# Down product of each pair of token tiles with seven block products instead of eight, all behind the last gate and up, and codes read over 128 partitions

## The chip, the cores and the metric

The kernel runs on all 8 cores of one Trainium2 chip. Each core computes the whole layer for one of 8 batch elements and needs nothing from the others. The time is the device time of the slowest core, in microseconds (us). The engines of a core are called as in the profile: PE (matmuls; PEld are its weight loads), DVE (VectorE), ACT (ScalarE), POOL (GpSimd), and SP, whose queue issues most DMAs.

## What is computed

```python
x = L0_attn_x                                   # [8, 2048, 1024] float32
xn = layernorm(x)
x = x + attn(xn, w_in, b_in, w_out, b_out) + ffn(xn, w_gate, w_up, w_down)
# attn: 16 heads of 64, causal, ALiBi bias
# ffn (inner width 4096): bitlinear(silu(bitlinear(x, w_gate)) * bitlinear(x, w_up), w_down)
# bitlinear(x, w): x rounded per token to integers -128..127 times a scale,
#                  w to -1, 0, 1 times one scale, then einsum('bsi,oi->bso')
```

## The kernel before

Each core handles 2048 tokens as 16 tiles of 128. First comes the layer norm with the v projection, then attention, then the output projection, then the feed forward part. While attention runs, the weights of gate, up and later down are read, averaged, turned into codes (-1, 0, 1 times a power of two, fp8), transposed in 32x32 blocks by DVE, stored to memory and read back into the arena `ar` (one big SBUF tensor that holds every tile; names such as `self.mg` are places in it).

The output projection (`tensor`, L684 to L695; DVE side L981 to L991) makes two banks per token tile. DVE adds a constant row into `oacc` (four buffers), ACT's queue stores them to `s_acc` (L882). The last head group (15) has to be normalized in this time: DVE takes the reciprocal of its sums (`dve_nrec`, L1017), ACT's queue stores and broadcasts it (`issue_nbc`, L579), and DVE multiplies (`dve_nmul`, L1023). PE may not start token tile 8 before both multiplications. SP's queue meanwhile loads the codes of up (`sp_wT`, L634).

In the feed forward part PE runs a loop over token tiles t (`for t in range(NT + LAG)`, LAG = 12). For each of the 16 tiles it makes 8 gate chains and 8 up chains of 8 matmuls each (L715, bf16 token codes stationary, fp8 weight codes moving, 128x512), over a ring of 6 PSUM banks. ACT takes the silu of a gate bank, DVE multiplies an up bank with it (`dve_up`, L1098), and then quantizes the 4096 products of each token (`dve_quant`: largest value L1108, scale and round L1119, twice a subtraction to bf16 L1126 and a transpose L1131). POOL's queue stores the two halves of the codes to `s_n2` (L1255), SP's queue reads them back transposed (`sp_n2T`, L620). In tiles 4 to 11 DVE also makes the codes of the down weights (`dve_code`, L1194 to L1208).

The down product of token tile s stands in the loop behind gate and up of tile s + 12: 2 halves of 32 matmuls (L737). So four of the 16 down products lie between gate and up products, and twelve behind the last. DVE adds the residual rows (`dve_y`, L1138: attention output plus x) and scales (L1147, four pieces for each half), POOL's queue stores the result (L1260).

The codes are read back by DMAs that each fill 32 partitions: pieces of 32 int32 (128 bytes) for token codes, of 128 bf16 (256 bytes) for weight codes.

## Time and profile before

| | us |
|---|---|
| median of 3 runs | 1261.99 (1261.76 to 1271.11) |
| the profiled execution | 1264.52 |
| its span on the slowest core (core 3) | 1262.9 |
| spans of the other cores | 1245.7 to 1259.5 |
| PE busy | 1150.2 (91%) |
| DVE busy | 816.7 (65%) |
| ACT busy | 492.4 (39%) |
| POOL busy | 68.1 (5%) |
| mean granted TensorE clock of core 3 | 0.972 |

The span goes from the first to the last instruction; the time of the execution is 1.6 us more. All rows below are of core 3. A matmul's own duration in the profile overlaps with its neighbours', so a stretch of matmuls is read by its length and its count, not by the mean duration.

### The profile page before, as it was taken

The page shows a single profiled execution, that of the slowest core. Times are in us where ns is not written, and L with a number is a line of the kernel's source. Part 1 is how long each engine was busy: PE and PEld are TensorE (multiplying, and loading weights), DVE is VectorE, ACT ScalarE, POOL GpSimd, SP SyncE. Part 2 cuts the span into 40 slices and gives each one's busy share as a digit, 9 for nine tenths or more (in the row PEclk, how much of TensorE's full clock was granted, in tenths as well). Part 3 has the DMA queues.
Part 4 walks back from the last instruction along what each step waited for, and adds up shares of the span by engine and source line. Part 5 has one row for each costly group of instructions (what it writes and reads, how often), then busy time and mean ns, then how long its engine had stood idle before and what let it go on. Part 6 is the DMA issues. An engine that isn't in the chain of part 4 may idle for free.

```text
span 1262.9 us, 19537 instructions; the slowest of 8 cores (1245.7 to 1262.9 us)
## 1 busy us (share of the span) xinstructions
PE 1150.2 (91%) x5770; PEld 504.8 (40%) x5770; DVE 816.7 (65%) x1246; ACT 492.4 (39%) x885; POOL 68.1 (5%) x90
## 2 busy tenths in 40 slices
PE   3789898689887788989999999999999999999998
PEld 1334433333332333334444444444444444444443
DVE  6774876676677898433466799999997545622222
ACT  4677577579787667501554111222111011000000
POOL 3121000000000000000000000000001000000000
PEclk9899999899998997989999999999999999999999
DMA  9587997887896777999667346595735145688982
GB/s 196 137 231 145 263 235 203 234 222 233 210 237 208 215 204 169 152 240 280 186 193 228 111 137 174 137 197 138 173 101 179 46 117 126 136 184 190 183 195 86
DMA packets 297044, 228.28 MB, mean 181 GB/s; under 512 B 247408, under 2 KB 249712, under 8 KB 296944
## 3 DMA queue, kind: packets, MB, share of 16 engines
q1 hardware_dynamic: 267264, 185.06, 59.0%
q0 software_dynamic: 26656, 33.05, 11.4%
q10 hardware_dynamic: 3024, 8.93, 2.2%
q8 instruction: 51, 0.84, 0.3%
q14 instruction: 49, 0.40, 0.1%
HBM read 184.80 MB, written 50.46 MB: 186 GB/s over the span
## 4 chain that ended last, share of the span: by engine, by line
PE 72%; DVE 10%; DMA 8%; issue 6%; ACT 2%; DVEq 1%; SPq 0%; ACTq 0%
PE pb L715 34%; PE pb L737 18%; PE pb L832 5%; PE pb L794 5%; DMA ar<-ar 4%; PE pb L810 4%; PE pb L695 3%; DMA ar<-x 3%; PE pb L653 2%; DVE ar L1194 2%; DVE ar L1198 2%; DVE ar L962 2%; DMA s_acc<-ar 1%; ACT ar L926 1%; DVE ar L1156 1%
## 5 line engine op out<-in xcount | busy, mean ns | idle before, releaser
L715 PE MATMUL pb<-ar 128*128 128x512 fp8e4 x2048 | 444.3, 379 | 2.7 <-DVE ar L1098 1.6
L926 ACT ACTIVATE ar<-pb,ar 128x512 bf16<-128x512 f32 (+3 forms) x522 | 262.8, 602 | 107.1 <-PE pb L819 63.1
L715 PEld LDWEIGHTS pb<-ar 128*128 128x128 bf16 x2048 | 199.6, 98 | 246.0 <-issue 7.2
L893 ACT ACTIVATE ar<-pb,ar 128x512 f32<-128x512 f32 x128 | 88.0, 687 | 350.4 <-PE pb L715 350.3
L737 PE MATMUL pb<-ar 128*128 128x512 fp8e4 x1024 | 221.7, 379 | 0.0
L794 PE MATMUL pb<-ar 128*128 128x512 bf16 x512 | 135.8, 393 | 26.7 <-DVE ar L1220 13.4
L1098 DVE SCALAR_TENSOR_TENSOR ar<-pb,ar 128x512 f32<-128x512 f32 x128 | 91.3, 736 | 104.3 <-PE pb L715 104.3
L737 PEld LDWEIGHTS pb<-ar 128*128 128x128 bf16 x1024 | 100.2, 98 | 120.8
L832 PE MATMUL pb<-ar 128*65 128x512 bf16 (+3 forms) x502 | 131.5, 356 | 9.6 <-DVE ar L962 9.4
L810 PE MATMUL pb<-ar 64*128 64x512 bf16 (+3 forms) x502 | 113.1, 354 | 20.6 <-ACT ar L926 12.2
L1147 DVE SCALAR_TENSOR_TENSOR ar<-pb,ar 128x128 f32<-128x128 f32 x128 | 35.7, 344 | 117.8 <-PE pb L737 116.9
L810 PEld LDWEIGHTS pb<-ar 64*128 64x128 bf16 x502 | 32.7, 93 | 116.4 <-issue 113.2
L1208 DVE STREAM_TRANSPOSE ar<-ar 128x512 bf16<-128x512 bf16 x96 | 68.3, 711 | 16.2 <-DVE ar L1198 9.8
L1194 DVE TENSOR_SCALAR ar<-ar 128x1024 f32<-128x1024 f32 x96 | 76.9, 801 | 1.8 <-DVE ar L1184 0.3
L794 PEld LDWEIGHTS pb<-ar 128*128 128x128 bf16 x512 | 42.1, 99 | 82.4 <-issue 46.4
L913 ACT ACTIVATE ar<-ar 128x1024 f32<-128x1024 f32 x68 | 72.3, 1064 | 0.2 <-DMA ar<-w_down 0.2
L832 PEld LDWEIGHTS pb<-ar 128*65 128x65 bf16 x502 | 48.6, 114 | 59.1 <-issue 32.6
L1108 DVE TENSOR_REDUCE ar<-ar 128x1 f32<-128x4096 f32 x16 | 70.4, 4398 | 0.7
L653 PE MATMUL pb<-ar 128*128 128x512 bf16 x256 | 64.0, 409 | 0.0
L695 PE MATMUL pb<-ar 128*128 128x512 bf16 x256 | 57.3, 386 | 6.8 <-DVE ar L988 6.8
L1255 POOL DMA_DIRECT2D s_n<-ar x32 | 23.1, 723 | 702.6 <-DVE ar L1131 702.6
L962 DVE COPY ar<-pb 65x512 f32<-65x512 f32 x64 | 40.6, 672 | 23.0 <-PE pb L832 22.4
(86 smaller groups left out, 795.3 us busy)
## 6 DMA issues: line engine op xcount, KB each, us to landing
ar<-w_gate SPq DMA_DIRECT2D x64, 512.0 KB, 5.9
ar<-w_up SPq DMA_DIRECT2D x64, 512.0 KB, 5.8
ar<-w_down SPq DMA_DIRECT2D x64, 512.0 KB, 7.3
ar<-x SPq DMA_DIRECT2D x32, 512.0 KB, 6.7
s_n<-ar POOLq DMA_DIRECT2D x32, 512.0 KB, 4.8
ar<-s_n SPq DMA_DIRECT2D x64, 256.0 KB, 7.5
s_acc<-ar ACTq DMA_DIRECT2D x16, 512.0 KB, 9.4
ar<-s_acc SPq DMA_DIRECT2D x16, 512.0 KB, 7.3
```

The costliest lines, as they stand in the source:

```text
L653: ins = e.matmul(self.P[k % 4][:], self.xnfm[:, 2048 * c + 128 * tile:2048 * c + 128 * tile + 128], self.wv[:, 1024 * c + 512 * half:1024 ...
L695: ins = e.matmul(self.P[2 + (k + 2) % 4][:], self.afm[c][:, 128 * t:128 * t + 128], self.wo[:, 1024 * c + 512 * half:1024 * c + 512 * half ...
L715: ins = e.matmul(self.P[g % 6][:], nT[t % 4][:, c // 2, c % 2], codes[:, c // 2, c % 2, 512 * oc:512 * oc + 512], start=(c == 0), stop=(c ...
L737: ins = e.matmul(self.P[y_bank(s, half)][:], n2T[n2T_at(s)][:, c // 2, c % 2], md[:, c // 2, c % 2, 512 * half:512 * half + 512], start=(c ...
L794: ins = e.matmul(self.P[proj_bank(hp, qk)][:], self.wqk[hp % 2][:, 1024 * qk + 128 * c:1024 * qk + 128 * c + 128], self.xnfm[:, 2048 * c + ...
L810: ins = e.matmul(self.P[at["bank"]][0:128, 0:z - a], self.k_fm[hp % 2][64 * loc:64 * loc + 64, 128 * ki:128 * ki + 128], self.q_fm[hp % 2] ...
L832: e.matmul(self.P[HBANK[self.chain[(hp, loc, j)] % 3]][0:65, a:z], self.v_sb[:, 1040 * ki + 65 * h:1040 * ki + 65 * h + 65], self.p_sb[loc ...
L893: e.activation(out=self.h2[t % 2][:, 512 * oc:512 * oc + 512], in_=self.P[(16 * t + oc) % 6][:], func=AF.Silu, scale=self.dqg[:, t:t + 1]) ...
L913: e.activation(out=self.wqb[n % NB], in_=self.wqb[n % NB], func=AF.Abs, accum_out=self.accs[:, r:r + 1]).then_inc(self.act["act_abs"], 1)
L926: ins = e.activation(out=self.p_sb[loc][at["ring"]][:, q0 - 512 * j:q1 - 512 * j], in_=self.P[at["bank"]][0:128, q0 - st["wlo"]:q1 - st["w ...
L1098: e.scalar_tensor_tensor(out=hs[:, 512 * oc:512 * oc + 512], in0=self.P[(16 * t + 8 + oc) % 6][:], scalar=self.dqu[:, t:t + 1], in1=hs[:, ...
L1194: own.inc(e.tensor_scalar(out=chunk, in0=chunk, scalar1=self.mav[w], scalar2=self.nmv[w], op0=ALU.min, op1=ALU.max))
```

## The change

Two token tiles (2p and 2p + 1) form a pair. The pair's codes are a matrix of 2x2 blocks A (rows: the two token tiles; columns: the two halves of the 4096 inner values), the down codes a matrix of 2x2 blocks B (inner halves by output halves). Before, the product of the pair took eight block products of 16 matmuls. The change makes seven (`pe_pair`), from five sums or differences of A blocks for each pair (`gp_asums`) and five sums or differences of B blocks made once (`gp_bsums`), both on POOL; DVE puts the seven results together into the four output blocks (`dve_pair`). Two of the seven are accumulated into banks that hold another product (M6 on M1, M7 on M4). The down products no longer stand in the loop over token tiles: all eight pairs come behind the last gate and up. The A sums of pair p may be made when pair p - 2 is finished (two sets of buffers). POOL makes the B sums behind its stores of tiles 11, 12 and 13, and the A sums of pair 0 behind those of tile 14. The result is now stored by ACT's queue.

The layouts of the stored codes change, so that a DMA that reads them back fills 128 partitions in pieces of 64 int32 (256 bytes) for token codes and 512 bf16 (1024 bytes) for weight codes. DVE's transposes of the token codes write every second int32, and each half tile of the down codes is stored by two DMAs of 128x4 pieces of 512 bytes instead of one of 128 pieces of 4096 bytes. In the gate and up products the stationary operand is read in steps of four bf16 instead of two.

In the output projection, DVE takes the reciprocal of group 15 behind token tile 1 instead of ahead of tile 0, and multiplies behind tile 5 instead of behind tiles 3 and 4. SP's queue waits for the broadcast rows of group 15 before it loads the codes of up.

```diff
+MS = dict(M1=0, M5=1, M3=2, M2=3, M4=4, M6=0, M7=4)
+FREED = {0: 5, 1: 2, 2: 3, 3: 4, 4: 6}
...
         e.wait_ge(self.pe["pe_pv"], self.N_PV)
+        e.wait_ge(self.d["d_rbc"], 32 * 16)
...
+        for t in (2, 3):
+            self.sp_n2T(e, t)
+        for i in range(4):
+            e.wait_ge(self.d["d_acc%d" % i], 16 * 4)
+        e.wait_ge(self.pe["pe_gate"], 8 * NT)
+        self.sp_res(e, 0)
+        e.wait_ge(self.pe["pe_up"], 8 * NT)
+        self.sp_res(e, 1)
+        for t in (4, 5):
+            self.sp_n2T(e, t)
+        for p in range(1, PAIRS):
+            e.wait_ge(self.dve["dve_y"], 4 * p)
+            self.sp_res(e, 2 * p)
+            self.sp_res(e, 2 * p + 1)
+            if p + 2 < PAIRS:
+                self.sp_n2T(e, 2 * p + 4)
+                self.sp_n2T(e, 2 * p + 5)
...
-        n2v = self.s_n2.rearrange("(t b i) (w q k) -> t q i w b k", b=4, i=32, q=4, k=32)
-        for q in range(4):
-            e.dma_start(out=self.n2T[at].bitcast(I32)[32 * q:32 * q + 32, :].rearrange("i (w b k) -> i w b k", b=4, k=32),
-                        in_=n2v[s, q]).then_inc(self.d["d_n2T%d" % at], 16)
+        e.wait_ge(self.d["d_n2s0"], 32 * (s + 1))
+        e.wait_ge(self.d["d_n2s1"], 32 * (s + 1))
+        if 2 <= s < 4:
+            e.wait_ge(self.dve["dve_n2b"], 2 * NT - 2)
+        elif 4 <= s < 6:
+            e.wait_ge(self.dve["dve_n2b"], 2 * NT)
+        elif s >= 6:
+            e.wait_ge(self.pe["pe_down"], 7 * (s // 2 - 2))
+        n2v = self.s_n2.rearrange("(t b i) (q w x) -> t b (i q) w x", b=4, i=32, q=4, w=8)
+        for b in range(4):
+            e.dma_start(out=self.n2T[at].bitcast(I32).rearrange("p (w b x) -> p b w x", w=8, b=4)[:, b],
+                        in_=n2v[s, b]).then_inc(self.d["d_n2T%d" % at], 16)
...
+    def pe_pair(self, e, p):
+
+        md = self.md.bitcast(F8).rearrange("p (s g w d r o) -> p s w d o g r", s=4, w=2, g=8, d=2, o=2)
+        n2T = [self.n2T[n2T_at(t)].rearrange("p (w t d o) -> p w d o t", w=8, d=2, o=2) for t in (2 * p, 2 * p + 1)]
+        asum = [tile.rearrange("p (w t d o) -> p w d o t", w=4, d=2, o=2) for tile in self.asum[p % 2]]
+        bsum = [tile.bitcast(F8).rearrange("p (s g w d r o) -> p s w d o g r", s=2, w=2, g=4, d=2, o=2) for tile in self.bsum]
+        whole = [md[:, 0:2], md[:, 2:4]]
+
+        if p == 0:
+            e.wait_ge(self.gp["gp_bsum"], 10)
+
+        e.wait_ge(self.gp["gp_asum"], 5 * p + 1)
+        self.pe_product(e, p, "M1", asum[0], bsum[0], 0)
+        e.wait_ge(self.gp["gp_asum"], 5 * p + 2)
+        self.pe_product(e, p, "M5", asum[1], whole[1], 4)
+        for t in (2 * p, 2 * p + 1):
+            e.wait_ge(self.d["d_n2T%d" % n2T_at(t)], 64 * (p // 3 + 1))
+        if p == 0:
+            e.wait_ge(self.dve["dve_h"], 8 * NT)
+        self.pe_product(e, p, "M3", n2T[0][:, 0:4], whole[0], 4)
+        e.wait_ge(self.gp["gp_asum"], 5 * p + 3)
+        self.pe_product(e, p, "M2", asum[2], whole[0], 0)
+        self.pe_product(e, p, "M4", n2T[1][:, 4:8], whole[1], 0)
+        e.wait_ge(self.gp["gp_asum"], 5 * p + 4)
+        e.wait_ge(self.dve["dve_s"], 6 * p + 1)
+        self.pe_product(e, p, "M6", asum[3], bsum[1], 0)
+        e.wait_ge(self.gp["gp_asum"], 5 * p + 5)
+        e.wait_ge(self.dve["dve_s"], 6 * p + 4)
+        self.pe_product(e, p, "M7", asum[4], bsum[2], 0)
+
+    def pe_product(self, e, p, name, a, w, g0):
...
+    def pe_product(self, e, p, name, a, w, g0):
+
+        adds = name in ("M6", "M7")
+        if not adds and bank_freed(p, MS[name]):
+            e.wait_ge(self.dve["dve_s"], bank_freed(p, MS[name]))
+        if p == 1 and name == "M1":
+            e.wait_ge(self.dve["dve_h"], 8 * NT)
+        for c in range(NO // 2):
+            k, d, o = c // 4, c // 2 % 2, c % 2
+            ins = e.matmul(self.P[down_bank(p, MS[name])][:], a[:, k, d, o], w[:, k // 2, k % 2, d, o, g0:g0 + 4],
+                           start=(c == 0 and not adds), stop=(c == NO // 2 - 1), skip_group_check=True)
+        ins.then_inc(self.pe["pe_down"], 1)
...
-        self.dve_nrec(e, 15)
...
-            if t in (3, 4):
-                self.dve_nmul(e, 15, t - 3)
+            if t == 1:
+                self.dve_nrec(e, 15)
+            if t == 5:
+                self.dve_nmul(e, 15, 0)
+                self.dve_nmul(e, 15, 1)
...
-            e.transpose(out=self.nb[u % 2].bitcast(I32), in_=self.nq.bitcast(I32)).then_inc(self.dve["dve_nb"], 1)
+            e.transpose(out=self.nb[u % 2].bitcast(I32).rearrange("p (m k d) -> p m d k", k=32, d=2),
+                        in_=self.nq.bitcast(I32).rearrange("p (m d k) -> p m d k", k=32, d=2)).then_inc(self.dve["dve_nb"], 1)
...
+        e.wait_ge(self.pe["pe_down"], m0 + 2)
+        if p:
+            e.wait_ge(self.dve["dve_s"], s0)
+        own.inc(e.tensor_copy(out=self.dsum, in_=bank[1]))
+        e.tensor_tensor(out=self.dsum, in0=bank[0], in1=self.dsum, op=ALU.subtract).then_inc(self.dve["dve_s"], 1)
+        for t in range(2):
+            e.wait_ge(self.d["d_res%d" % t], 32 * (p + 1))
+            own.inc(e.tensor_tensor(out=self.acc[t], in0=self.acc[t], in1=self.xr[t], op=ALU.add))
+        if p:
+            e.wait_ge(self.dve["dve_y"], y0)
+        e.wait_ge(self.pe["pe_down"], m0 + 3)
+        own.inc(e.tensor_copy(out=self.esum, in_=bank[2]))
+        e.tensor_tensor(out=out(c12), in0=col(bank[1]), in1=col(self.esum), op=ALU.add).then_inc(self.dve["dve_s"], 1)
+        own.settled(e)
+        e.wait_ge(self.dve["dve_s"], s0 + 2)
+        if p:
+            e.wait_ge(self.d["d_y0"], 16 * p)
+            e.wait_ge(self.d["d_y1"], 16 * p)
+        y(c12, 1, 0)
+        e.wait_ge(self.pe["pe_down"], m0 + 4)
+        e.tensor_tensor(out=self.esum, in0=self.esum, in1=bank[3], op=ALU.subtract).then_inc(self.dve["dve_s"], 1)
+        e.wait_ge(self.pe["pe_down"], m0 + 5)
+        own.inc(e.tensor_copy(out=self.fsum, in_=bank[3]))
+        own.settled(e)
+        e.tensor_tensor(out=out(c21), in0=col(bank[4]), in1=col(self.fsum), op=ALU.add).then_inc(self.dve["dve_s"], 1)
+        e.wait_ge(self.dve["dve_s"], s0 + 4)
+        y(c21, 0, 1)
+        e.wait_ge(self.pe["pe_down"], m0 + 6)
+        e.tensor_tensor(out=out(c22), in0=col(bank[0]), in1=col(self.esum), op=ALU.add).then_inc(self.dve["dve_s"], 1)
+        e.wait_ge(self.dve["dve_s"], s0 + 5)
+        y(c22, 1, 1)
+        e.wait_ge(self.pe["pe_down"], m0 + 7)
+        e.tensor_tensor(out=out(c11), in0=col(bank[4]), in1=col(self.dsum), op=ALU.add).then_inc(self.dve["dve_s"], 1)
+        e.wait_ge(self.dve["dve_s"], s0 + 6)
+        y(c11, 0, 0)
...
+        n2v = self.s_n2.rearrange("(t p) (q s x) -> t p s q x", p=128, q=4, s=4)
+        for t in range(NT):
+            for hf in range(2):
+                e.wait_ge(self.dve["dve_n2b"], 2 * t + hf + 1)
+                for k in range(2):
+                    e.dma_start(out=n2v[t, :, 2 * hf + k], in_=self.n2b[hf].bitcast(I32).rearrange("p (s q x) -> p s q x", s=2, q=4)[:, k]).then_inc(self.d["d_n2s%d" % hf], 16)
+            if t in (11, 12, 13):
+                self.gp_bsums(e, range(0, 4) if t == 11 else range(4, 7) if t == 12 else range(7, 10))
+            if t == 14:
+                self.gp_asums(e, 0)
+        for p in range(1, PAIRS):
+            self.gp_asums(e, p)
...
+        p, u, v = (tile.bitcast(F8) for tile in self.bsum)
+        ops = [(1, u, (0, 0), (0, 1), ALU.add), (0, None, (0, 1), (1, 1), ALU.subtract), (0, p, (0, 0), (1, 1), ALU.add),
+               (0, v, (1, 0), (1, 1), ALU.add), (0, None, (1, 0), (0, 0), ALU.subtract)]
...
+            e.tensor_tensor(out=quad(*q0, s) if dst is None else dst[:, 4096 * s:4096 * s + 4096],
+                            in0=quad(*q0, s), in1=quad(*q1, s), op=op, saturate=False).then_inc(self.gp["gp_bsum"], 1)
...
+    def gp_asums(self, e, p):
+
+        if p < 2:
+            e.wait_ge(self.pe["pe_gate" if p == 0 else "pe_up"], 8 * NT)
+        else:
+            e.wait_ge(self.pe["pe_down"], 7 * (p - 1))
+        for t in (2 * p, 2 * p + 1):
+            e.wait_ge(self.d["d_n2T%d" % n2T_at(t)], 64 * (p // 3 + 1))
+        (a11, a12), (a21, a22) = ([self.n2T[n2T_at(t)][:, 2048 * k:2048 * k + 2048] for k in range(2)] for t in (2 * p, 2 * p + 1))
+        for i, (a, b, op) in enumerate([(a11, a22, ALU.add), (a11, a12, ALU.add), (a21, a22, ALU.add),
+                                        (a21, a11, ALU.subtract), (a12, a22, ALU.subtract)]):
+            e.tensor_tensor(out=self.asum[p % 2][i], in0=a, in1=b, op=op).then_inc(self.gp["gp_asum"], 1)
```

How the instructions stand now is shown at three places. On POOL, behind the last load of attention weights, before (`s_n` and `s_n2` are both printed as s_n here):

```order
L1269 DMA ar<-w_in 128x8x128 x12
L1255 DMA s_n<-ar 128x1024 x26
L1260 DMA y<-ar 128x1024
L1255 DMA s_n<-ar 128x1024 x2
L1260 DMA y<-ar 128x1024
```

and now:

```order
L1353 DMA s_n<-ar 512x1x128 x48
L1380 TENSOR_TENSOR ar<-ar 128x4096 x4
L1353 DMA s_n<-ar 512x1x128 x4
L1380 TENSOR_TENSOR ar<-ar 128x4096 x3
L1353 DMA s_n<-ar 512x1x128 x4
L1380 TENSOR_TENSOR ar<-ar 128x4096 x3
L1353 DMA s_n<-ar 512x1x128 x4
L1394 TENSOR_TENSOR ar<-ar 128x2048 x5
L1353 DMA s_n<-ar 512x1x128 x4
L1394 TENSOR_TENSOR ar<-ar 128x2048 x35
```

Ten additions over fp8 codes now stand between the stores of tiles 11 to 14, the five of pair 0 ahead of the stores of tile 15, and 35 behind them; the stores of the result have gone from this queue.

On PE, the end of the last up product and one pair as it was (four chains of 32 for two token tiles; the number at a row's start is its place on the engine):

```order
1988 L715 MATMUL pb3<-ar 128x512 x8
1989 L737 MATMUL pb6<-ar 128x512 x32
1990 L737 MATMUL pb7<-ar 128x512 x32
1991 L737 MATMUL pb0<-ar 128x512 x32
1992 L737 MATMUL pb1<-ar 128x512 x32
```

and as it is now, with the first pair:

```order
1982 L727 MATMUL pb3<-ar 128x512 x8
1983 L778 MATMUL pb6<-ar 128x512 x16
1984 L778 MATMUL pb7<-ar 128x512 x16
1985 L778 MATMUL pb0<-ar 128x512 x16
1986 L778 MATMUL pb1<-ar 128x512 x16
1987 L778 MATMUL pb2<-ar 128x512 x16
1988 L778 MATMUL pb6<-ar 128x512 x16
1989 L778 MATMUL pb2<-ar 128x512 x16
```

A pair has become seven chains of 16 over five banks, the last two of them into banks 6 and 2 again.

On DVE, two token tiles of the down part before:

```order
1048 L1135 TENSOR_SCALAR ar<-ar 128x1
1049 L1138 TENSOR_TENSOR ar<-ar 128x1024
1050 L1147 SCALAR_TENSOR_TENSOR ar<-pb0,ar 128x4x32 x4
1051 L1147 SCALAR_TENSOR_TENSOR ar<-pb1,ar 128x4x32 x4
1052 L1135 TENSOR_SCALAR ar<-ar 128x1
1053 L1138 TENSOR_TENSOR ar<-ar 128x1024
1054 L1147 SCALAR_TENSOR_TENSOR ar<-pb2,ar 128x4x32 x4
1055 L1147 SCALAR_TENSOR_TENSOR ar<-pb3,ar 128x4x32 x4
```

and a pair now:

```order
1107 L1216 COPY ar<-pb0 128x512
1108 L1218 TENSOR_TENSOR ar<-pb7,ar 128x512
1109 L1221 TENSOR_TENSOR ar<-ar 128x1024 x2
1110 L1225 COPY ar<-pb1 128x512
1111 L1227 TENSOR_TENSOR ar<-pb0,ar 128x4x4x32
1112 L1208 SCALAR_TENSOR_TENSOR ar<-ar 128x512
1113 L1235 TENSOR_TENSOR ar<-ar,pb2 128x512
1114 L1237 COPY ar<-pb2 128x512
1115 L1239 TENSOR_TENSOR ar<-pb3,ar 128x4x4x32
1116 L1208 SCALAR_TENSOR_TENSOR ar<-ar 128x512
1117 L1243 TENSOR_TENSOR ar<-pb7,ar 128x4x4x32
1118 L1208 SCALAR_TENSOR_TENSOR ar<-ar 128x512
```

(a last L1247 and L1208 follow). The four scaling instructions L1208 and the two residual additions L1221 now read both inputs from SBUF; before, L1147 had one of its inputs in a PSUM bank.

## Rows read from the trace of the kernel before

**Rows 1.** The page: its first line.

```profile
span 1262.9 us, 19537 instructions; the slowest of 8 cores (1245.7 to 1262.9 us)
```

**Rows 2.** Critical chain in order of time: start us, length us, what.

```profile
955.35 13.81 PE pb L737 x64
969.16 27.63 PE pb L715 x128
...
1079.67 179.59 PE pb L737 x832
```

**Rows 3.** Waits of PE over the span: waited for, us, times, longest.

```profile
PE pb L695 <- DVE ar L988: 6.8, 2, 6.1
...
PE pb L715 <- DVE ar L1098: 1.6, 6, 0.3
```

**Rows 4.** Timeline of the output projection: start, us, engine, line, idle before.

```profile
535.09 13.97 PE L695 MATMUL pb<-ar 128*128 128x512 bf16 x64 [0.69 <-DVE ar L988]
555.12 36.26 PE L695 MATMUL pb<-ar 128*128 128x512 bf16 x160 [6.06 <-DVE ar L988]
...
551.96 1.22 DVE L1023 TENSOR_TENSOR ar<-ar 64x1024 bf16<-64x1024 f32 x1 [9.00 <-DMA ar<-s_rec]
554.29 1.29 DVE L988 TENSOR_TENSOR ar<-pb,ar 128x512 f32<-128x512 f32 x2 [1.11 <-DMA s_acc<-ar]
...
533.54 31.39 SPq L634 DMA_DIRECT2D ar<-s_mu  x4
...
541.33 51.26 ACTq L882 DMA_DIRECT2D s_acc<-ar  x16
```

**Rows 5.** Timeline of DVE, quantization of token tile 12.

```profile
956.38 4.42 DVE L1108 TENSOR_REDUCE ar<-ar 128x1 f32<-128x4096 f32 x1
...
961.75 2.35 DVE L1119 TENSOR_SCALAR ar<-ar 128x4096 f32<-128x4096 f32 x1
964.28 1.23 DVE L1126 TENSOR_SCALAR ar<-ar 128x2048 bf16<-128x2048 f32 x1 [0.17 <-DVE ar L1119]
...
968.43 1.25 DVE L1131 STREAM_TRANSPOSE ar<-ar 128x1024 int32<-128x1024 int32 x1 [0.17 <-DVE ar L1126]
```

**Rows 6.** Groups by line and form, DVE: busy us, mean ns of one.

```profile
L1208 DVE STREAM_TRANSPOSE ar<-ar 128x512 bf16<-128x512 bf16 x96 | 68.3, 711 | 16.2 <-DVE ar L1198 9.8 <-DVE ar L1201 5.6
L988 DVE TENSOR_TENSOR ar<-pb,ar 128x512 f32<-128x512 f32 x32 | 21.6, 687 | 24.8 <-PE pb L695 23.7 <-DMA s_acc<-ar 1.1
L1138 DVE TENSOR_TENSOR ar<-ar 128x1024 f32<-128x1024 f32 x16 | 19.6, 1225 | 3.0 <-DVE ar L1135 2.6 <-DMA ar<-x 0.5
```

**Rows 7.** Groups by line and form, POOL.

```profile
L1234 POOL CAST ar<-ar 128x1024 bf16<-128x1024 f32 x16 | 16.6, 1040 | 72.0 <-ACT ar L854 72.0
L1269 POOL DMA_DIRECT2D ar<-w_in x16 | 14.4, 902 | 240.8 <-PE pb L794 240.8
```

**Rows 8.** Timeline, the stores of token tile 15 on POOL beside DVE.

```profile
1091.35 1.23 DVE L1126 TENSOR_SCALAR ar<-ar 128x2048 bf16<-128x2048 f32 x1
1091.78 0.92 POOL L1255 DMA_DIRECT2D s_n<-ar  x1 [34.24 <-DVE ar L1131]
...
1094.53 0.53 POOL L1255 DMA_DIRECT2D s_n<-ar  x1 [1.84 <-DVE ar L1131]
```

**Rows 9.** Timeline of POOL, first stores of token tiles 10, 11 and 12.

```profile
919.81 0.91 POOL L1255 DMA_DIRECT2D s_n<-ar  x1 [25.45 <-DVE ar L1131]
...
948.54 0.91 POOL L1255 DMA_DIRECT2D s_n<-ar  x1 [25.45 <-DVE ar L1131]
...
967.46 0.92 POOL L1255 DMA_DIRECT2D s_n<-ar  x1 [15.63 <-DVE ar L1131]
```

**Rows 10.** Weight loads of PE, from the page: busy us, mean ns.

```profile
L715 PEld LDWEIGHTS pb<-ar 128*128 128x128 bf16 x2048 | 199.6, 98 | 246.0 <-issue 7.2
L794 PEld LDWEIGHTS pb<-ar 128*128 128x128 bf16 x512 | 42.1, 99 | 82.4 <-issue 46.4
```

**Rows 11.** Line L535, the 16 loads of attention rows for the residual.

```profile
DMA to landing us min/median/max: 5.0/7.3/8.6
```

218 lines of the change are left out of this document (97 added, 121 removed).

## The prediction

> **What bounds the kernel now.** I read the page first: a span of 1262.9 us [rows 1] for an execution of 1264.52. The critical chain in order of time then shows what the feed forward part waits for. A token tile's gate and up is one stretch of 128 matmuls in 27.63 us, the last thirteen down products are one stretch of 832 matmuls in 179.59 [rows 2]: 0.216 us each, without a gap. The waits of PE say the same: over all 2048 gate and up matmuls it waited 1.6 us for DVE's L1098 [rows 3]. Tiles 4 to 11 are the exception in another form: their stores on POOL follow each other by 948.54 - 919.81 = 28.73 us instead of 27.63 [rows 9], since DVE, with the down codes to make, sets that pace. In the down part DVE, ACT and POOL follow PE. So a matmul less there is worth 0.216 us, as long as the work that feeds it keeps up.
>
> A second place is the output projection. PE waits 0.69 and 6.06 us for DVE's L988. DVE stands there until 551.96 for the broadcast rows of group 15 (9.00 us idle), and then until 554.29 for a store to `s_acc` whose issue began at 541.33. Both transfers run beside the four 1 MB loads of up codes, issued from 533.54 over 31.39 us [rows 4].
>
> **The matmuls.** A pair takes 7 x 16 = 112 matmuls instead of 128, 24.2 us instead of 27.6. Eight pairs save 128 x 0.2158 = **27.6 us**, all on the path. Nothing is gained or lost by the down products' leaving the loop: tiles 12 to 15 ran at PE's pace with them [rows 2], and DVE has less to do there without them. Mixed into the gate and up they hid DVE's last quantization, which now lies beside the first pair.
>
> **The output projection.** DVE reaches the reciprocal behind token tile 1, where PE's queue of four banks covers it, and the loads of up wait for the broadcast. With the 4 MB out of the way, broadcast and first store have to land by about 548, when PE wants its bank: both are issued at 540 to 542, and the store landed 12.8 us later beside the loads. Against the median of 7.3 for a half megabyte [rows 11] that is in time within a microsecond. Of the 6.75 us of stall [rows 4] I take back **6.0** (bounds 0 and 6.75). Up codes are needed 13.8 us into the gate stage, at about 600. Their loads start by 552 at the latest, with the last issue starting 12.8 us later and taking up to 31 to land before: 596 even without the larger pieces. I cost that at nothing; if the cover were gone, a few us.
>
> **Strides and transposes.** Stationary operands are read in steps of 8 bytes instead of 4. A load took 98 ns with steps of two elements and 99 with none [rows 10], so doubling the step should be free. It would have to cost more than twice as much before it shows beside 216 ns. DVE's two transposes of a tile write every second word. One took 1.25 us for 1024 words [rows 5]; L1208, whose output is spread too, 711 ns for 512 [rows 6]: both 0.7 to 0.8 elements per ns, so the spread costs nothing that shows. I take 0. If each took twice as long, tiles 4 to 11, where DVE is the pace, would lose 8 x 2.5 = 20 us. POOL's stores now have 512 pieces each: its loads with 1024 pieces took 902 ns to issue [rows 7], a store of 128 pieces 530 [rows 8]; four issues of up to 0.9 us in a tile of 27.6 change nothing.
>
> **DVE in a pair.** Three copies, six sums with a PSUM input and four scalings at 0.69 (L988), two residual sums at 1.22 (L1138) [rows 6], and eight gaps of 0.17 [rows 5]: 9.0 + 2.4 + 1.4 = 12.8 us of 24.2. M6 needs the first difference (7 + 1.6 = 8.5 us into the pair, wanted at 17.3). M7 needs the fourth sum: behind M4's end at 17.3 a copy and a sum, 19.0, wanted at 20.7. It fits by 1.7 us. In the first pair it doesn't: DVE is still quantizing tile 15 for 14.3 us behind the last up (as 955.35 to 969.7 here [rows 2, 5]), and then has 9.0 us to the fourth sum: 23.3, so M7 waits **+2.6**. At the end a sum and a scaling of 0.69 with their gap follow M7 where one scaling of 1.1 did: **+1.0** with the issue from ACT.
>
> **POOL's additions.** This is the term that no row prices. POOL's only arithmetic is a cast with one input, 1040 ns for 1024 elements [rows 7], 1.02 ns each. An addition of 2048 elements with two inputs lies between one pass, 2.1 us, and two, 4.2; those over 4096 fp8 codes between 4.2 and 8.3. Five a pair are 10 to 21 us of 24.2, so they fit at either end. The B sums start when tile 11 is stored, at 948.54 + 3 [rows 9], some 4 us ahead of tile 13. At 8.3 each, four take until 2 us into tile 14, where the stores of tile 12 (due at 967.5) come 18 us late, three more with the stores between until 2 into tile 15, the last three until 2 us behind the last up. Then M1 waits for the stores of tile 14 and one addition, about 9 us. At 6 or less all is ready. By itself the work costs 0 to 10 us.
>
> What can cost more is that POOL and DVE get in each other's way. The trace shows one case: POOL took 0.92 us to issue a store while DVE's L1126 ran, ending 0.12 us after it, and 0.53 when DVE ran something else [rows 8]. The same 0.91 to 0.92 stands with each of tiles 10 to 12 [rows 9]. POOL waits for that instruction to end. The other direction, DVE behind a long POOL instruction, occurs nowhere in the trace. From 0 (no waits) to the 65 us worked out under the second rival plus the 10 above, I take **+10**: about 1 us a pair and a little at the start, since the one wait that shows is short and off the path, and the six DVE instructions at issue total 5.2 us a pair.
>
> The Trainium skill ("SBUF — State Buffer", Who interferes with whom) says that a DVE instruction in a two-port mode, or with two SBUF inputs against a POOL instruction that reads SBUF, shares a port pair with POOL as an exclusive lock, and that whoever comes second waits for the whole of the first. The 0.12 us behind DVE's end agrees with it in the one direction seen. The Trainium skill ("GPSIMD Engine Reference", Elementwise) gives 4497 ns for an addition of 2048 fp32 elements; by that figure five would take an estimated 22.5 us, still below 24.2, and the B sums would end an estimated 9 us later than at 8.3.
>
> **Sum.** -27.6 - 6.0 + 2.6 + 1.0 + 10 = -20. That is 1244.5 for the profiled execution; its 1264.5 stood 2.5 above the median of the runs, so **1242** for the median.
>
> **The rivals.**
>
> (1) As forecast: the additions run beside PE, 1242; own range 1229 (POOL costs nothing, no stall left) to 1250. For it: both ends of the price fit, DVE has 11 us spare a pair. Against it: the margins of POOL at the upper price (3 us a pair) and of M7 (1.7) are thin.
>
> (2) DVE and POOL exclude each other in both directions; slower. Place one, tiles 13 to 15 beside the B sums: the quantization has three instructions that move 1.7 elements per ns where L1138 moves 0.8 (L1119, twice L1126 [rows 5, 6]), and each may wait for a POOL piece of up to 8.3 us. With 6 on average that is 18 us. The slack is 15.5 - 14.3 = 1.2 us until the first up bank of the next tile is ready, plus six chains of ring, 10.4. So 6 to 7 are lost a tile, some 20 in all. Place two, the pairs: two residual sums and four scalings have two SBUF inputs. With an addition of POOL ahead of each of five, a pair takes at least 5 x 4.2 + 5.2 = 26.0 us and at most 12.8 + 21 = 33.8; at 29.8, +5.6 a pair, +45 in all. With the 9 for the late start that is 74 in place of the 10: 1306; bounds 1265 to 1330. It decides from about 3 us an addition: at 2.1, DVE's 12.8 + 10.5 = 23.3 still fits under 24.2 and the tiles lose nothing. For it: the row of 0.92. Against: nothing shows DVE waiting, and all L1126 took 1.23.
>
> (3) Between the two: additions of some 3 us or exclusion for one kind of instruction only. Then about 10 in the tiles and 2 a pair come instead of the 10: 1242 - 10 + 26 = 1258.
>
> (4) The residual rows come late. `acc` has one buffer per token tile of the pair, so its four loads start when the pair before is scaled, 1.6 us into a pair, and must land by 13.5 to leave M7 alone. Four issues and 7.3 to 8.6 of landing [rows 11] give 11 to 12; with the 2 MB of codes and 1 MB of results around them it could be 16, +2.5 a pair, 1242 + 18 = 1260.
>
> (5) The transposes slow down: 1262.
>
> **How the numbers follow.** (1) 0.48, (2) 0.33, (3) 0.09, (4) 0.06, (5) 0.04. The forecast is that of (1), 1242. The range reaches from 1228 into (2), to 1300; beyond it lie most of the upper half of (2), 0.17, and about 0.02 below. About 1% is what a measurement of this kernel can tell from no change. Faster than 1249.4: nearly all of (1) and a little of (3), 0.47. Within 1%: (3), (4), (5) mostly, and the lower edge of (2), 0.19. Slower than 1274.6: 0.34.
>
> **What would show it.** Right: the pairs follow each other at about 25 us; PE's waits in the output projection fall from 6.75 to under 1; POOL's additions last under 4.2 us from start to start; DVE's L1119 and L1126 keep 2.35 and 1.23. Wrong: DVE's two-input instructions or L1126 start late or last several us beside a POOL addition; PE waits for POOL at M1, M2 or M6, or for DVE at M7; gate and up tiles 13 to 15 longer than 27.63; a pair of 29 us or more.

## The result: 1325.15 us, slower, and the profile after

The changed kernel takes 1325.15 us (median of 5 runs, lowest 1322.04) where the kernel before takes 1261.99; the ratio is 1.0461, 95% interval 1.0423 to 1.0498. All ratios below leave out single runs in which the cores of one die ran at a lower clock. Each is taken against the kernel before as it ran beside that kernel (medians 1266.32, 1266.19 and 1272.15 for the runs further down), so it is not the quotient with 1261.99. The forecast of 1242 missed it, and so did the range up to 1300.

The page after, on the slowest core, its span and its busy times, beside [rows 1]:

```profile
span 1325.5 us, 19462 instructions; the slowest of 8 cores (1304.6 to 1325.5 us)
...
PE 1146.2 (86%) x5642; PEld 539.4 (41%) x5642; DVE 996.8 (75%) x1214; ACT 493.1 (37%) x885; POOL 344.5 (26%) x157
```

The 128 matmuls are gone, yet the span is 62.6 us longer. The waits of PE (waited for, us, times, longest) say for what, beside [rows 3]:

```profile
PE pb L778 <- DVE ar L1239: 53.5, 7, 20.7
...
PE pb L727 <- DVE ar L1159: 17.1, 9, 9.4
...
PE pb L778 <- DVE ar L1218: 7.7, 1, 7.7
...
PE pb L727 <- DVE ar L1044: 0.9, 1, 0.9
```

L727 is the gate and up product, L778 the down product of a pair, L1239 DVE's fourth sum, which M7 waits for. The last row is the output projection: of its 6.75 us of stall [rows 4] nothing is left, and from its first matmul to the first gate matmul it takes 56.4 us instead of 65.0. In the feed forward part PE nowhere waits for POOL. It waits for DVE, 78.3 us.

DVE has hardly more to compute. The groups by line and form (busy us, mean ns of one) show what it does with the time, beside [rows 5] and [rows 6]:

```profile
L1394 POOL TENSOR_TENSOR ar<-ar 128x2048 bf16<-128x2048 bf16 x40 | 174.1, 4421 | 63.3 <-PE pb L778 63.3
...
L1380 POOL TENSOR_TENSOR ar<-ar 128x4096 fp8e4<-128x4096 fp8e4 x10 | 80.1, 8085 | 0.3
...
L1180 DVE TENSOR_SCALAR ar<-ar 128x4096 f32<-128x4096 f32 x16 | 69.3, 4332 | 1.7
...
L1221 DVE TENSOR_TENSOR ar<-ar 128x1024 f32<-128x1024 f32 x16 | 64.9, 4074 | 21.2 <-DMA ar<-x 21.2
...
L1187 DVE TENSOR_SCALAR ar<-ar 128x2048 bf16<-128x2048 f32 x32 | 59.0, 1843 | 4.9 <-DVE ar L1180 2.8 <-DVE ar L1192 0.5
...
L1208 DVE SCALAR_TENSOR_TENSOR ar<-ar 128x512 f32<-128x512 f32 x32 | 51.7, 1616 | 4.3 <-DVE ar L1227 1.7
...
L1192 DVE STREAM_TRANSPOSE ar<-ar 128x1024 int32<-128x1024 int32 x32 | 39.9, 1246 | 5.4 <-DVE ar L1187 5.2
...
L1211 DVE TENSOR_SCALAR ar<-ar 128x2 f32<-128x2 f32 x8 | 24.6, 3071 | 0.0
...
L1239 DVE TENSOR_TENSOR ar<-pb,ar 128x512 f32<-128x512 f32 x8 | 5.5, 692 | 0.8
```

L1180 took 2.35 us before (then L1119), L1187 1.23 (L1126), L1221 1.225 (L1138). They do the same work on the same shapes and now take 4.33, 1.84 and 4.07 on average. The transposes, written with gaps, kept 1246 ns, and the sums with a PSUM operand kept 692.

Single instructions show how. The timeline of DVE after (start us, us, engine, line), in token tile 13's quantization, in the first pair and in a steady pair:

```profile
989.35 13.42 DVE L1180 TENSOR_SCALAR ar<-ar 128x4096 f32<-128x4096 f32 x1
...
1072.18 22.52 DVE L1221 TENSOR_TENSOR ar<-ar 128x1024 f32<-128x1024 f32 x2
1072.18 21.39 DVE L1221 TENSOR_TENSOR ar<-ar 128x1024 f32<-128x1024 f32 x1
...
1140.28 3.98 DVE L1208 SCALAR_TENSOR_TENSOR ar<-ar 128x512 f32<-128x512 f32 x1
1144.18 4.03 DVE L1211 TENSOR_SCALAR ar<-ar 128x2 f32<-128x2 f32 x1
...
1152.11 1.23 DVE L1221 TENSOR_TENSOR ar<-ar 128x1024 f32<-128x1024 f32 x1 [2.52 <-DMA ar<-x]
1156.22 2.13 DVE L1221 TENSOR_TENSOR ar<-ar 128x1024 f32<-128x1024 f32 x1 [2.88 <-DMA ar<-x]
...
1159.98 2.83 DVE L1208 SCALAR_TENSOR_TENSOR ar<-ar 128x512 f32<-128x512 f32 x1 [0.24 <-DVE ar L1227]
```

(the second row of 1072.18 is the first of the two alone), and POOL in the same stretches:

```profile
978.07 22.55 POOL L1380 TENSOR_TENSOR ar<-ar 128x4096 fp8e4<-128x4096 fp8e4 x3
...
1072.25 20.23 POOL L1394 TENSOR_TENSOR ar<-ar 128x2048 bf16<-128x2048 bf16 x5
...
1139.64 22.63 POOL L1394 TENSOR_TENSOR ar<-ar 128x2048 bf16<-128x2048 bf16 x5 [12.37 <-PE pb L778]
```

L1180 begins at 989.35 in the middle of a row of three POOL additions, the row ends at 1000.62, and L1180 at 1002.77: it waited for the end and then took its 2.15. At 1072.18 the first of DVE's two residual sums begins 0.07 us ahead of POOL's row of five and still takes 21.39 us: it waits until the row ends at 1092.48. The second takes its 1.2. Even L1211, which scales two numbers per partition, lasts 4.03 us.

In a steady pair it is otherwise. L1208 begins 0.64 us into a row of five and is done 4.62 into it, and L1211 is done as the next addition ends: here DVE gets in at the end of the addition that runs, though the row goes on. L1208 comes 3.2 us late, and SP issues the residual loads only when it is done:

```profile
1144.33 0.33 SPq L559 DMA_DIRECT2D ar<-s_acc  x1
```

So DVE waits 2.5 and 2.9 us for them in front of L1221, the second L1221 takes 0.9 more than its own time, and the next L1208 2.1 more. The 3.8 us of L1211 lie beside the loads.

The timeline of PE shows what a pair costs, beside the unbroken 832 matmuls of [rows 2]:

```profile
1132.89 27.20 PE L778 MATMUL pb<-ar 128*128 128x512 fp8e4 x112 [6.76 <-DVE ar L1239]
1164.96 26.54 PE L778 MATMUL pb<-ar 128*128 128x512 fp8e4 x112 [4.86 <-DVE ar L1239]
```

A steady pair takes 31 to 33 us instead of 24.2. Two things are in it: a wait of 4.8 to 6.8, and 112 matmuls that take 26.5 or 27.2 us instead of 112 x 0.2158 = 24.2. The windows (length, busy us per engine, granted clock, DMA share, GB/s) show the clock:

```profile
592.00:745.00 153.00, 153.00 (x711) 80.14 (x710) 107.06 (x125) 57.23 (x97) 16.79 (x20) 1.00 0.61 175
...
943.00:1072.00 129.00, 106.28 (x467) 53.06 (x465) 118.91 (x69) 16.50 (x24) 110.50 (x31) 0.91 0.23 62
1132.90:1160.10 27.20, 27.20 (x112) 13.06 (x112) 16.72 (x13) 0.00 (x0) 20.45 (x5) 0.89 0.54 158
```

A stretch without stalls is granted 2.4 GHz throughout. In the stretch that follows a wait of 6.76 us, part of the time is at 1.2 GHz; a mean of 0.89 over 27.20 us is about 6 us at the lower level, which loses the 3.0 us by which the stretch is longer.

### The profile page after: what moved, and what is told of

Its sections match the earlier page's. It is cut to its first block, busy times and chain, and to the rows that moved or that the text cites. A ratio compares the mean times of both kernels' runs of the same rounds, so it can differ in the third digit from the quotient of the medians.

```text
span 1325.5 us, 19462 instructions; the slowest of 8 cores (1304.6 to 1325.5 us)
## 1 busy us (share of the span) xinstructions
PE 1146.2 (86%) x5642; PEld 539.4 (41%) x5642; DVE 996.8 (75%) x1214; ACT 493.1 (37%) x885; POOL 344.5 (26%) x157
## 4 chain that ended last, share of the span: by engine, by line
PE 60%; DVE 22%; issue 7%; DMA 7%; ACT 2%; SPq 1%; DVEq 1%; ACTq 0%
PE pb L727 27%; PE pb L778 11%; PE pb L834 6%; PE pb L872 5%; PE pb L708 4%; DMA ar<-x 4%; PE pb L850 4%; DVE ar L1180 3%; DVE ar L1221 3%; DMA ar<-ar 3%; DVE ar L1187 2%; PE pb L666 2%; DVE ar L1293 2%; DVE ar L1297 2%; DVE ar L1169 1%
## 5 line engine op out<-in xcount | busy, mean ns | idle before, releaser
L727 PE MATMUL pb<-ar 128*128 128x512 fp8e4 x2048 | 449.4, 382 | 18.2 <-DVE ar L1159 17.1
L727 PEld LDWEIGHTS pb<-ar 128*128 128x128 bf16 x2048 | 231.5, 114 | 235.2 <-issue 30.5
L778 PE MATMUL pb<-ar 128*128 128x512 fp8e4 x896 | 213.2, 403 | 61.1 <-DVE ar L1239 53.5
L1353 POOL DMA_DIRECT2D s_n<-ar x64 | 54.2, 866 | 566.5 <-DVE ar L1192 560.4
L1394 POOL TENSOR_TENSOR ar<-ar 128x2048 bf16<-128x2048 bf16 x40 | 174.1, 4421 | 63.3 <-PE pb L778 63.3
L778 PEld LDWEIGHTS pb<-ar 128*128 128x128 bf16 x896 | 103.7, 117 | 170.4 <-issue 89.5
L834 PE MATMUL pb<-ar 128*128 128x512 bf16 x512 | 138.7, 399 | 23.7 <-DVE ar L1319 12.1
L1221 DVE TENSOR_TENSOR ar<-ar 128x1024 f32<-128x1024 f32 x16 | 64.9, 4074 | 21.2 <-DMA ar<-x 21.2
L850 PEld LDWEIGHTS pb<-ar 64*128 64x128 bf16 x502 | 32.8, 93 | 117.2 <-issue 113.7
L1380 POOL TENSOR_TENSOR ar<-ar 128x4096 fp8e4<-128x4096 fp8e4 x10 | 80.1, 8085 | 0.3
L1401 POOL DMA_DIRECT2D ar<-w_in x16 | 14.3, 902 | 238.9 <-PE pb L834 238.9
L834 PEld LDWEIGHTS pb<-ar 128*128 128x128 bf16 x512 | 42.4, 100 | 80.6 <-issue 45.0
```

What stands on the lines that cost most here:

```text
L727: ins = e.matmul(self.P[g % 6][:], nT[t % 4][:, w, d, o], codes[:, w, d, o, 4 * oc:4 * oc + 4], start=(c == 0), stop=(c == ND - 1))
L778: ins = e.matmul(self.P[down_bank(p, MS[name])][:], a[:, k, d, o], w[:, k // 2, k % 2, d, o, g0:g0 + 4], start=(c == 0 and not adds), stop ...
L834: ins = e.matmul(self.P[proj_bank(hp, qk)][:], self.wqk[hp % 2][:, 1024 * qk + 128 * c:1024 * qk + 128 * c + 128], self.xnfm[:, 2048 * c + ...
L850: ins = e.matmul(self.P[at["bank"]][0:128, 0:z - a], self.k_fm[hp % 2][64 * loc:64 * loc + 64, 128 * ki:128 * ki + 128], self.q_fm[hp % 2] ...
L1221: own.inc(e.tensor_tensor(out=self.acc[t], in0=self.acc[t], in1=self.xr[t], op=ALU.add))
L1394: e.tensor_tensor(out=self.asum[p % 2][i], in0=a, in1=b, op=op).then_inc(self.gp["gp_asum"], 1)
```

## The bill by stages

A gate and up part without stalls is 446.0 us long, and the 896 matmuls of the down part are 193.4 (896 x 0.2158). From the PE timelines of each kernel's slowest core:

| | gate and up | down |
|---|---|---|
| before | 445.9 (and 221.0 = 1024 x 0.2158 in all for down) | |
| after | 467.0, +21.0 | 274.1, +80.7 |
| all additions 8 columns long (first run below) | 446.0 | 197.5, +4.1 |
| only A sums 8 columns long | 467.0, +21.0 | 197.4 |
| only B sums 8 columns long | 446.0 | 264.8, +71.4 |

Of the 80.7, waits are 61.2 (53.5 + 7.7) and the stretches from M7 of the first pair on, in part at the lower clock, bring 17.0 (their lengths less 0.2158 a matmul).

The stages of the slowest core aren't the whole of the time. In the changed kernel the other seven cores have 466.3 to 467.0 and 265.5 to 268.7 us. The part ahead of the first gate matmul differs by 12 us between the cores of that run (568.8 to 580.4) and by 18 in the first run below (574.1 to 592.0), so the slowest cores of two kernels differ by more than these stages.

## The experiments

**The theory**: POOL's additions and DVE's instructions with only SBUF operands (not all of them, as the last section says) exclude each other, and DVE pays. **Its rivals**: the additions are not at fault, but the strides, the transposes or the loads; or POOL is too slow by itself.

### Additions of eight columns

```diff
-    e.tensor_tensor(out=self.asum[p % 2][i], in0=a, in1=b, op=op)
+    e.tensor_tensor(out=self.asum[p % 2][i][:, 0:8], in0=a[:, 0:8], in1=b[:, 0:8], op=op)
```

The same for the B sums. The products then read blocks of the right size whose sums are missing, as the quadrants stand in memory. It is run with both cut, with only the A sums cut, and with only the B sums cut.

> The changed kernel with all 50 additions of POOL cut to 8 columns; the products read whole blocks of codes instead of the sums, so the output is not the reference's, and PE, DVE and all DMAs do as much as in the changed kernel. Theory X (POOL's long additions hold VectorE's two-port and two-SBUF-input instructions, and PE waits for those): nearly all of the loss is gone, L1180 back at 2.35 us and L1221 at 1.22, no lowered clock behind tile 12, and the time is 1232, 30 us under the kernel before (128 matmuls fewer and the output projection's 6 us). Rival S (the schedule itself: loads of residual rows into one buffer, the thin margin of M7, all downs behind the last up): stays above 1260, with PE's waits for L1239 of some 5 us a pair still there. Rival C (the clock falls because the seven products come denser, whatever the waits): about 1232 + 20, granted clock 0.9 in the pairs.

Measured: **1237.15 us**, ratio 0.9774 (0.9740 to 0.9807). The waits of PE in the feed forward part:

```profile
PE pb L780 <- DVE ar L1241: 2.1, 1, 2.1
...
PE pb L727 <- DVE ar L1161: 1.6, 6, 0.3
```

By the ratio that is 28.5 us under the kernel before; the forecast's sum without its 10 for the additions has 30.0. So the first rival falls: the strides, the transposes and the loads cost nothing that shows, and the matmuls saved are worth their 27.6. M7 of the first pair waits 2.1 us where 2.6 were taken.

> The changed kernel with only the 40 additions over token codes cut to 8 columns (the products read whole blocks of token codes instead, so the output is not the reference's); the ten additions over weight codes stay. Theory X: tiles 13 to 15 lose what they lose in the changed kernel, the pairs do not: 1232 + 25 to 35, so 1257 to 1267, pairs at 24.2 us. Rival S: as the changed kernel, 1325, since the pairs keep their waits.

Measured: one run, 1255.19. The stall of the tiles is the same as after, to the tenth:

```profile
PE pb L727 <- DVE ar L1160: 17.1, 9, 9.4
...
PE pb L779 <- DVE ar L1240: 2.1, 1, 2.1
```

> The changed kernel with only the ten additions over weight codes cut to 8 columns (the products read whole blocks of weight codes instead of the sums, so the output is not the reference's); the 40 additions over token codes stay. Theory X: tiles 13 to 15 at 27.6 us, pairs at 31 to 33 us as in the changed kernel: 1232 + 55 to 65, so 1287 to 1297. Rival that the additions' price alone does it (POOL behind PE, no exclusion): 1240 to 1250, since five take 20.3 us of 24.2 and the late start is gone.

Measured: 1308.42, ratio 1.0338 (1.0293 to 1.0382), 11 to 21 us above what was expected. The tiles are free of stalls and the pairs keep theirs (53.9 us for L1240, the longest 23.1).

So the B sums cost 21 us in the tiles and the A sums 67.3 in the pairs (264.8 less 197.5). The remaining 9.3 of the down part come only with both. 6.0 of them are one wait: PE waits 7.7 us for L1218 in the changed kernel and 1.7 for the same instruction here. With the tiles held back, DVE scales tile 15 beside the A sums of the first pair, and that L1180 takes 11.08 us instead of the 4.97 that it takes here. The stall of over 20 us at M7 of the first pair stands in both kernels. The other 3 us come of comparing two slowest cores, whose down parts are some 6 and some 3 us longer than those of the other cores.

21.0 + 67.3 + 9.3 = 97.6 on the slowest core. The other seven, by the same subtraction, have 88 to 92, and the two times, 1325.15 and 1237.15, differ by 88. By this the additions cost 88 to 98 us where the sum had 10.

### The output projection alone

The three edits of the output projection in the kernel before; the wait stands ahead of the four loads of up codes.

```diff
+        e.wait_ge(self.d["d_rbc"], 32 * 16)
...
-        self.dve_nrec(e, 15)
...
+            if t == 1:
+                self.dve_nrec(e, 15)
+            if t == 5:
+                self.dve_nmul(e, 15, 0)
+                self.dve_nmul(e, 15, 1)
```

> The kernel before with only the three edits to the output projection (reciprocal behind tile 1, multiplications behind tile 5, loads of up codes behind the broadcast). If these are worth what the trace of before says, PE's waits for L988 of 6.75 us fall to under 1 and the time is 1256, 6 us less. If the gain in the changed kernel came from the wider transfers instead, the loads of up codes in 32-partition pieces come late here and the time is 1262 or more.

Measured: six runs of 1264.55 to 1276.09, ratio 1.0035 (1.0006 to 1.0064). The stall of the output projection goes, as after (56.4 us on seven of the cores), but here the loads of up codes, still over 32 partitions each, take 32.96 us to issue, and what is queued behind them on SP comes late. The waits of PE and of ACT:

```profile
PE pb L716 <- ACT ar L894: 10.2, 2, 9.6
```

```profile
ACT ar L914 <- DMA ar<-w_down: 17.1, 3, 9.8
```

In the changed kernel the same four loads take 16.97 us to issue, and L727 waits for no ACT. The 8.6 us of the output projection thus come from the reordering, and reading the codes over 128 partitions is what lets the kernel keep them; the reordering alone brought nothing in the end. A kernel with only the wide reads wasn't tried.

### POOL additions beside the kernel before

27 additions of 2048 columns on POOL in tiles 4 to 14 of the kernel before, whose results nobody reads or waits for:

```diff
+                if 4 <= s < NT - 1:
...
+                    for i in range(2 + s % 2):
...
+                        e.tensor_tensor(out=self.mu[:, 4096 + 2048 * (n % 6):6144 + 2048 * (n % 6)], in0=self.mu[:, 0:2048], in1=self.mu[:, 2048:4096],
+                                        op=ALU.add).then_inc(self.gp["gp_xb"], 1)
```

> The kernel before with 27 additions of 2048 bf16 on POOL that nobody waits for (over up codes that are no longer needed), two or three behind the result store of each token tile 4 to 14. Nothing else changes. Theory X: L1138 (two SBUF inputs) rises from 1.22 to 8 to 13 us in those tiles, L1147 (one input in PSUM) keeps 0.34, and the time stays at the kernel before's, since VectorE has 10 us spare in a token tile and PE's banks are four tiles deep. Rival (POOL's traffic slows every VectorE instruction a little): L1147 rises too, L1138 by less than 1 us.

Measured: seven runs of 1263.88 to 1273.71, ratio 1.0032 (0.9996 to 1.0067). The groups of DVE and POOL:

```profile
L1138 DVE TENSOR_TENSOR ar<-ar 128x1024 f32<-128x1024 f32 x16 | 61.4, 3838 | 17.4 <-DMA ar<-x 15.9 <-DVE ar L1135 1.6
...
L1147 DVE SCALAR_TENSOR_TENSOR ar<-pb,ar 128x128 f32<-128x128 f32 x128 | 35.4, 343 | 62.0 <-PE pb L737 59.6 <-DVE ar L1138 2.3
...
L1269 POOL TENSOR_TENSOR ar<-ar 128x2048 bf16<-128x2048 bf16 x27 | 110.7, 4126 | 0.2
```

The sum of two SBUF inputs goes from 1225 ns [rows 6] to 3838; the scaling with a PSUM input stays at 343. The timeline shows two cases on the same core, DVE and then POOL:

```profile
1181.11 10.97 DVE L1138 TENSOR_TENSOR ar<-ar 128x1024 f32<-128x1024 f32 x1 [3.24 <-DMA ar<-x]
...
1195.10 1.23 DVE L1138 TENSOR_TENSOR ar<-ar 128x1024 f32<-128x1024 f32 x1 [0.50 <-DMA ar<-x]
```

```profile
1178.90 12.08 POOL L1269 TENSOR_TENSOR ar<-ar 128x2048 bf16<-128x2048 bf16 x3
...
1195.63 8.63 POOL L1269 TENSOR_TENSOR ar<-ar 128x2048 bf16<-128x2048 bf16 x2
```

DVE comes second at 1181.11 and stands until the third addition ends at 1190.98, through two ends at which it could have gone on. At 1195.10 it comes first, keeps its 1.23, and POOL's two take 8.63 instead of 8.08. This is the exclusion in both directions, shown without the change. The Trainium skill ("SBUF — State Buffer", Who interferes with whom) has whoever comes second wait for the whole of the first; the trace agrees for a single instruction, and here DVE waits for more than that. The time stays, because DVE had room: PE never waited for it.

### The same, with a pause behind each addition

Each addition waits for the semaphore of the one before it.

```diff
+                        if n >= 1:
+                            e.wait_ge(self.gp["gp_xb"], 16 + n)
```

> The kernel before with the same 27 additions on POOL in tiles 4 to 14 as in the run with additions that nobody waits for, but each behind a semaphore wait for the one before it, so that POOL has a short pause after each instead of starting the next at once. Theory R (DVE stands behind a whole row, because POOL takes the port again before DVE can): the sums of DVE's L1138 line that begin beside a row of two or three additions no longer last up to 10.97 us but at most one addition, 1.2 to 5.3 us, mean of the sixteen near 2.5 us instead of 3.84. Theory O (DVE waits for the row however it is spaced, for instance because the waiting instruction is only let in when POOL is idle for long): still single ones of 7.5 to 11 us and a mean near 3.8. The time stays within 1% of the kernel before under both.

Measured: 1268.11 in one run. On the slowest core every L1138 came ahead of POOL's row, so it says nothing. On core 5 the residual rows came late, and the timelines of DVE and POOL there are:

```profile
1152.05 4.61 DVE L1138 TENSOR_TENSOR ar<-ar 128x1024 f32<-128x1024 f32 x1 [1.59 <-DMA ar<-x]
...
1179.19 5.10 DVE L1138 TENSOR_TENSOR ar<-ar 128x1024 f32<-128x1024 f32 x1 [1.10 <-DMA ar<-x]
```

```profile
1151.49 13.29 POOL L1269 TENSOR_TENSOR ar<-ar 128x2048 bf16<-128x2048 bf16 x3
...
1179.12 13.29 POOL L1269 TENSOR_TENSOR ar<-ar 128x2048 bf16<-128x2048 bf16 x3
```

DVE begins 0.56 us into a row of three and is done 5.17 us after the row's start: one addition of 4.06 and its own 1.2. The row takes 13.29 us instead of 12.08. The longest of the sixteen is 5.10 here, and 5.59 on any core, where the run without pauses has 10.97 to 13.44 on six cores.

The theory of the row (R) holds for these rows: with a short pause DVE gets in after one addition. That POOL without a pause always keeps DVE out isn't so, as the steady pairs of the changed kernel showed above. On its eight cores, a DVE instruction stood waiting at 213 ends of an addition with the next following at once; 56 passed and 157 let it in. All 56 lie in rows that POOL begins right behind its stores (the B sums behind tile 12, the A sums of the first two pairs), as are the rows of the run without pauses, where all 30 passed; the rows that begin behind a wait for PE (the other six pairs) let DVE in every time. What decides it is not shown.

### The pause in the changed kernel

```diff
+            if i:
+                e.wait_ge(self.gp["gp_asum"], 5 * p + i)
             e.tensor_tensor(out=self.asum[p % 2][i], in0=a, in1=b, op=op)
```

> The changed kernel, each of POOL's five A sums of a pair behind a semaphore wait for the one before it. Theory R (POOL takes the port again at once, so DVE stands behind whole rows): DVE gets in between two additions; the pair of 22.52 us for two residual sums at the start becomes about 8, single waits are 4 us at most, and the pairs lose less, 2 to 4 us each of their 7: 1300 to 1312. Theory O (spacing changes nothing): 1320 to 1330, and still waits through several additions. A third possibility: DVE gets in, but POOL is then later by each of DVE's instructions and PE waits for POOL instead: 1315 to 1330 with PE's waits on POOL's line.

Measured: 1315.08, ratio 1.0356 (1.0294 to 1.0418); 10 us less than the 1325.15 of the changed kernel (13 by the ratios), and slightly less of a gain than R promised (1300 to 1312). The pair of residual sums at the start shows the gain, and a steady pair shows why there is no more:

```profile
1071.36 10.39 DVE L1221 TENSOR_TENSOR ar<-ar 128x1024 f32<-128x1024 f32 x2
...
1159.76 3.98 DVE L1208 SCALAR_TENSOR_TENSOR ar<-ar 128x512 f32<-128x512 f32 x1
1163.66 4.02 DVE L1211 TENSOR_SCALAR ar<-ar 128x2 f32<-128x2 f32 x1
```

22.52 us became 10.39. But in a steady pair of the changed kernel DVE had already stood behind one addition at a time, and PE still waits 4.98 us in each pair. The pause treats the row, not the exclusion.

### The scale of two columns made once

L1211 makes the down scales of a pair, two numbers per partition, and waited 3.8 us a pair. Here it makes all sixteen ahead of the first pair.

> The changed kernel with the 128x2 scale product of each pair (L1211, 4.03 us each in the changed kernel, behind an addition of POOL) made once for all pairs. Theory X with turns (each VectorE instruction that shares with POOL waits for the addition that runs): one turn less a pair, M7's wait falls from 4.8 to 6.8 us to 1 to 3, 1325 - 20 to 28 = 1297 to 1305. If VectorE waits for the row of additions as a whole rather than for the one that runs, the next such instruction takes the wait over and the time stays within 5 us of 1325.

Measured: 1329.27, ratio 1.0498 (1.0461 to 1.0534), no gain. PE waits 51.5 us for L1240 in place of 53.5. With L1211 gone the next SBUF instruction, L1222, stood behind an addition in its place (1.74 and 3.85 us in a pair), and the residual rows were no earlier, since their loads are issued when L1208 is done, as before. L1211's wait lay beside these loads and not on the path. That the time stayed does not speak for waits behind whole rows: the steady rows let DVE in after one addition here too.

### The A sums on DVE

```diff
-            if t == 14:
-                self.gp_asums(e, 0)
...
+        if 1 <= p < PAIRS - 1:
+            self.asums(e, p + 1)
```

The same five additions leave POOL and stand on DVE, at the head of the pair before; the first pair's stand behind tile 14, the second's inside the first pair. The B sums stay on POOL.

> The changed kernel with only the A sums moved to VectorE; the ten B sums stay on POOL where they are. Theory X: pairs at 24.2 to 24.8 us, tiles 13 to 15 lose the 21 us of the changed kernel: 1257 (as the run with short A sums, 1255). Rival: the sums on VectorE cost what POOL's cost, since the engine is then late itself: 1290 or more.

Measured: eight runs of 1256.03 to 1274.33, ratio 0.9961 (0.9944 to 0.9977). PE waits 22.6 us for L1161 in the tiles and 6.3 at the first pairs, and the rest of the pairs run freely. Five bf16 additions take DVE 5.76 us, where POOL needs 20.2.

With the B sums shared as well, seven pieces on POOL and three on DVE behind tiles 12 and 13:

> The changed kernel with the five A sums of each pair on VectorE (bf16, at the start of the pair before; those of pair 0 behind tile 14, those of pair 1 behind the third block of pair 0), and the ten B sums split: seven on POOL, each started behind the stores of a tile so that it is over before the next two-port instruction of VectorE, three on VectorE behind tiles 12 and 13. Same result as the reference. Theory X (exclusion between the two engines is the whole loss): VectorE takes 5 x 1.1 us more a pair, 18.4 of 24.2, PE does not wait, and the time is that of the run with short additions, 1237 (1232 to 1243), under the kernel before. Rival S (VectorE's own work makes it late once it does all the sums): pairs of 26 us or more, 1250 or above.

Measured: three runs of 1244.97 to 1251.85, ratio 0.9859 (0.9816 to 0.9902), 8 to 15 us above what was expected. The timeline of DVE and of POOL shows one cause:

```profile
993.71 16.00 DVE L1393 TENSOR_TENSOR ar<-ar 128x4096 fp8e4<-128x4096 fp8e4 x2
```

```profile
995.61 21.45 POOL L1393 TENSOR_TENSOR ar<-ar 128x4096 fp8e4<-128x4096 fp8e4 x2
```

An fp8 addition of 4096 takes DVE 4.38 us alone. Two beside POOL's took 16.00, and PE waited 6.9 us for the tile behind them. At the first pairs it waited 2.9 and 3.0 us for the fourth sum.

### Never both at once

DVE makes one piece of the B sums behind each of tiles 11, 12 and 13, and POOL begins its pieces of the tile behind it:

```diff
+            if 11 <= t <= 13:
+                e.wait_ge(self.dve["dve_b"], t - 10)
...
+            if t in (11, 12, 13):
+                self.bsums(e, {11: (6,), 12: (4,), 13: (5,)}[t], dve=True)
```

In a pair, the residual sums and the first scaling stand behind the fourth sum.

> The version with A sums on DVE, rearranged so that DVE and POOL never add at once: DVE makes one B piece behind each of tiles 11, 12 and 13, POOL begins its pieces of those tiles (1, 2 and 2, then 2 behind tile 14's A sums) only when DVE's is done, and the two residual sums and the first scaling of a pair stand behind its fourth sum instead of ahead of it. If that version fell short of the 1237 of the kernel with all additions cut to eight columns because of these collisions (6.9 us at tile 13/14) and of the late fourth sum in the first two pairs (5.9 us), the three stalls go, their slow clock with them, and it takes 1237 to 1243. If DVE is simply too full, the stall only moves to another tile or to each pair: 1248 to 1256.

Measured: three runs of 1237.46, 1239.21 and 1243.78, ratio **0.9754** (0.9667 to 0.9842). It beats both kernels; whether by more than 2% against the one before, three runs leave open. PE in its timeline:

```profile
953.98 88.19 PE L727 MATMUL pb<-ar 128*128 128x512 fp8e4 x400 [3.99 <-DVE ar L1167]
1042.00 17.43 PE L782 MATMUL pb<-ar 128*128 128x512 fp8e4 x80
1059.78 7.07 PE L782 MATMUL pb<-ar 128*128 128x512 fp8e4 x32 [0.35 <-DVE ar L1228]
1068.54 169.38 PE L782 MATMUL pb<-ar 128*128 128x512 fp8e4 x784 [1.68 <-DVE ar L1409]
```

From the second pair on, 784 matmuls run in 169.38 us, 0.216 each. A stall of 4.0 us stands near the end of tile 12, and 1.7 us go where the second pair's A sums end late. They replace 6.9 and 5.9. The semaphores and the new place of the residual sums came in together, and which brought how much was not taken apart.

## Why the prediction was wrong, step by step

- **The matmuls, -27.6**: right. With short additions the whole down part is 197.5 us against 221.0; 2.1 of it is the wait of M7, and 1.9 what the 800 matmuls behind it took beyond 0.2158 each.
- **The output projection, -6.0**: the stall went (56.4 us instead of 65.0: 8.6, more than the stall, since the 160 matmuls behind it had taken 36.26 us, 0.227 each [rows 4]). That the loads of up are costed at nothing "even without the larger pieces" is wrong: without the larger pieces the kernel lost the gain again (ratio 1.0035), through the loads of down weights queued behind them on SP. The step looked at when the up codes are needed, and not at who stands behind them in the queue.
- **Strides and transposes, 0**: right. A transpose stayed at 1246 ns. A weight load went from 98 to 114 ns, beside 216 of the matmul.
- **The first pair, +2.6**: 2.1 where nothing else is late. **The end, +1.0**: 0.4 (from the last matmul to the end of the span, 4.0 us after and 3.6 before).
- **The price of an addition**: 4.05 us and 7.5 (8.1 on average beside DVE's waits), inside the bounds of 2.1 to 4.2 and 4.2 to 8.3, at the upper end. So five take 20.2 of 24.2 us, and POOL keeps up by itself: PE never waits for its additions, and the second rival falls too.
- **POOL's additions, +10**: this is the step that failed. They cost 98 on the slowest core (21 in the tiles, 67.3 in the pairs, 9.3 where the two meet) and 88 by the times. It was taken from one row in one direction, "the one wait that shows is short and off the path". That row [rows 8] is POOL behind an instruction of 1.23 us. It could not be long, because the instruction ahead of it wasn't, and the other direction didn't show because POOL had no long arithmetic at all beside DVE. An exclusion seen from its short side shows that it is there, not what it costs from the long side; that side's price was in the sum's own bounds, 4.2 us a time.
- **Rival (2)** is what happened, at 0.33. It gave 1306, bounds 1265 to 1330. Its 20 for the tiles measured 21. Its 45 for the pairs, with the 9 for a late start, stands against 77. Two things were not in it. The first residual sum of the first pair stood behind the whole row of five, the A sums of the second, which made one wait of PE 20.7. And the clock fell behind the stalls, 17.0 us. L1211, two numbers per partition, wasn't in the list of DVE's work either; it waits like a full instruction, but beside the loads, at no cost that shows. L1119 had been named as one that may wait a single piece of 8.3; it waited 11.1 behind a row.
- **Rival (4)**, the late residual rows, came true as a consequence: 21.2 us of DVE waiting for them after, since the scaling that releases their buffers stood behind an addition.

Two of its figures don't come out, and nothing hangs on them: 5 x 4.2 + 5.2 is 26.2, not 26.0, and by the 4497 ns that the prediction cites from the Trainium skill ("GPSIMD Engine Reference", Elementwise) ten additions of 4096 would end an estimated 7 us later than at 8.3, not 9.

What the prediction said would show it wrong did: L1119's successor at several us beside an addition, M7 waiting for DVE, tiles 13 to 15 over 27.63, a pair over 29.

## What to carry to other kernels

Before an idle engine is given work, ask not only whether it has the time, but which instructions of its neighbour it excludes, how many of these stand on the path, and what each costs if it waits for the longest new instruction, or for a whole row of them. Where the two can't overlap, their times are one sum: here 20.2 us of POOL and 5.2 of DVE's instructions with only SBUF operands come to 25.4 in a pair of 24.2, and DVE's have their places in it. The same additions cost DVE 5.8 us, and that was the faster kernel once the two engines' additions were kept apart.

A transfer that is held back moves everything queued behind it on its engine; the reordering paid only together with the wider reads.

## What the runs showed of the hardware

- POOL adds two blocks in 4.05 us for 2048 bf16 columns and 7.5 for 4096 fp8 (where no DVE instruction waits or is waited for, in the last run), 2.0 and 1.8 ns a column. DVE takes 1.15 for the first and 4.38 for the second: 0.56 and 1.07 ns. The type nearly doubles DVE's time for a column and leaves POOL's about as it is.
- Which DVE instructions waited: additions of two SBUF inputs, in fp32 and fp8; the scaling with an SBUF second operand; tensor_scalar from SBUF to SBUF with 4096, 2048 and even 2 columns. Which did not, beside the same rows: anything with a PSUM operand (692 and 343 ns unchanged), the transposes (1246), the reduction over 4096 (4.4 us), and tensor_scalar on a single column (154 ns). Two columns waited 4.03 us and one did not.
- A row of POOL instructions issued back to back can hold DVE off until its end (10.97 us behind the rest of three, 13.42 behind the rest of three long ones, 21.39 behind five), and in other places lets it in after one (3.98 in a row of five). A semaphore wait between the additions, one that held POOL up for about 0.1 us, let DVE in after one each time (5.59 at most in the kernel beside the one before).
- After each wait of 5 to 7 us in an otherwise dense stretch, the granted clock was at 1.2 GHz for part of the next one: 1.9 to 3.0 us lost for each pair, 14.1 behind six waits of 32.8 in all. Here a stall cost 0.4 of its length more than it shows.
